# A four-layer graph network on one core: lists of copied edges as 16-bit numbers, eight to a register load, and another split of the copies between ScalarE and VectorE

**Profiler page.** How to read it: one execution, slowest core, us unless ns; L and a number is a source line. 1 busy time by engine, 2 the same in 40 slices (tenths; PEclk the granted TensorE clock), 3 DMA queues, 4 the chain that set the end, 5 groups by cost and what they waited for, 6 DMA issues and landing times.

```text
span 8326.6 us, 191591 instructions
## 1 busy us (share of the span) xinstructions
PE 5254.7 (63%) x25470; PEld 4327.8 (52%) x25470; DVE 3975.1 (48%) x21682; ACT 3882.3 (47%) x26451; POOL 6148.5 (74%) x6461
## 2 busy tenths in 40 slices
PE   6888888888343444344333344434469999899988
PEld 5667676767333333333333333333357777777776
DVE  5555555556555555555544444444452333333333
ACT  5666666665555555555555555555541111111111
POOL 6777777775677777777677777777757777777776
PEclk9999999999999999999999999999985666666665
DMA  3222222221333333333222222222234444444444
GB/s 85 55 56 55 55 55 55 55 55 46 85 82 85 85 82 84 83 84 84 65 41 41 41 41 41 41 41 41 41 88 116 118 117 117 117 114 119 116 117 95
DMA packets 539428, 623.29 MB, mean 75 GB/s; under 512 B 247040, under 2 KB 422913, under 8 KB 538113
## 3 DMA queue, kind: packets, MB, share of 16 engines
q0 software_dynamic: 203008, 312.23, 19.1%
q1 hardware_dynamic: 335193, 296.80, 12.4%
q10 hardware_dynamic: 112, 4.92, 0.3%
HBM read 588.73 MB, written 24.58 MB: 74 GB/s over the span
## 4 chain that ended last, share of the span: by engine, by line
POOL 53%; issue 24%; PE 10%; ACT 4%; DVE 3%; ACTq 2%; DMA 2%; DVEq 1%; POOLq 1%; SPq 0%
POOL gat L526 53%; ACT cols L839 3%; PE ps L596 2%; ACTq L827 2%; PE ps L603 2%; PE pre L678 1%; DVE cols L990 1%; PE pre L681 1%; DVEq L978 1%; PE pre L628 1%; PE ps L652 1%; PE pre L619 1%; DMA gat<-in_x,idx 1%; ACT msg L870 1%; PE pre L603 0%
## 5 line engine op out<-in xcount | busy, mean ns | idle before, releaser
L596 PE MATMUL ps<-hot,msg 128*96 128x64 f32 x9984 | 1778.0, 355 | 1110.4 <-DVE nodes_b L1015 613.2
L839 ACT ACTIVATE cols<-nodes_a 96x1 f32 x16640 | 1991.8, 194 | 967.2 <-issue 961.1
L596 PEld LDWEIGHTS ps<-hot,msg 128*96 128x96 f32 x9984 | 1628.5, 264 | 1322.9 <-DVE nodes_b L1015 674.2
L526 POOL DMA_INDIRECT gat<-tab_a,idx x1664 | 1586.7, 954 | 516.6 <-issue 497.3
L526 POOL DMA_INDIRECT gat<-tab_h,idx x1560 | 1525.4, 978 | 485.5 <-issue 474.4
L526 POOL DMA_INDIRECT gat<-in_x,idx x1560 | 1486.0, 953 | 501.5 <-issue 462.5
L526 POOL DMA_INDIRECT gat<-tab_x,idx x1560 | 1485.3, 952 | 498.4 <-issue 471.9
L990 DVE COPY cols<-nodes_a 96x1 f32 x9984 | 1202.4, 150 | 771.0 <-issue 770.1
L596 PE MATMUL ps<-hot,gat 128*96 128x64 f32 x3328 | 633.1, 372 | 1116.9 <-DMA gat<-tab_x,idx 680.4
L839 ACT ACTIVATE cols<-nodes_b 96x1 f32 x8320 | 999.6, 194 | 610.8 <-issue 608.4
L596 PEld LDWEIGHTS ps<-hot,gat 128*96 128x96 f32 x3328 | 568.4, 275 | 1209.7 <-issue 978.1
(11 more groups left out here) (121 smaller groups left out, 3758.8 us busy)
## 6 DMA issues: line engine op xcount, KB each, us to landing
attr<-in_attr SPq DMA_DIRECT2D x832, 192.0 KB
drow<-in_dst_rows SPq DMA_DIRECT2D x832, 64.0 KB
attr<-in_attr0T SPq DMA_DIRECT2D x416, 64.0 KB
gat<-tab_a,idx POOLq DMA_INDIRECT x1664
gat<-in_x,idx POOLq DMA_INDIRECT x1560
gat<-tab_h,idx POOLq DMA_INDIRECT x1560
gat<-tab_x,idx POOLq DMA_INDIRECT x1560
bwin<-tab_b SPq DMA_DIRECT2D x832, 24.0 KB
```

Of the source, the lines that this page charges most:

```text
L526: pool.indirect_dma_start(out=gat[:, to, j * D:(j + 1) * D], out_offset=None, in_=table, in_offset=bass.IndirectOffsetOnAxis(ap=idx[:, ind ...
L596: mm = pe.matmul(ps[b][0:D, 0:WIN], lhs[:, j * D:(j + 1) * D], hot[:, g.slot(4), j * WIN:(j + 1) * WIN], start=(j == 0), stop=(j == J - 1))
L839: ins = act.activation(cols[0:D, column(place):column(place) + 1], XT[l][:, bass.ds(node, 1)], ACT.Identity)
```

**Old kernel.**

- time, median of 3 runs: 8333.7 us (8331.37 to 8350.49)
- profiled execution: 8328.5 us, span 8326.6 us
- busy: PE, DVE, ACT, POOL: 5254.7, 3975.1, 3882.3, 6148.5 us (63, 48, 47, 74%)
- chain that ended last: POOL 53%, issue 24%, PE 10%, ACT 4%, DVE 3%
- gathers of layers 0, 1, 2, 3: 1560, 1560, 1560, 1664; mean busy 953, 978, 952, 954 ns
- column copies: ScalarE, VectorE: 24960 (194 ns each), 14976 (150 ns each)
- start of layers 1, 2, 3, about: 2.1, 4.15, 6.15 ms

**Computes.**

```python
# layer 0
msg  = relu(x[src] + edge_attr_32 @ We + be)
h    = x + segment_sum(msg, dst)
h    = relu(h @ W1 + b1) @ W2 + b2;  batch norm, relu
# layer 1
h    = gelu(x @ W_pre + b_pre)
y    = x + segment_sum(h[src] * edge_attr_96, dst)
out  = y + gelu(gelu(y @ W1 + b1) @ W2 + b2)
# layer 2
h    = segment_sum(x[src], dst) + (1 + eps) * x
h    = relu(h @ W1 + b1) @ W2 + b2;  batch norm, relu
# layer 3
e    = relu(concat(x[src], x[dst]) @ Wm1 + bm1) @ Wm2 + bm2
m    = segment_sum(e * edge_attr_96, dst)
out  = relu(concat(x, m) @ Wu1 + bu1) @ Wu2 + bu2
```

**Modification.** Ahead of the layers, the kernel reads the source numbers of all 26 copied groups with one DMA, VectorE converts them to 16-bit numbers, and a second DMA stores them to HBM as one contiguous row per lap. In the laps a list is loaded from that row. A register load takes eight numbers where it took four. ScalarE copies 384 columns of a lap (24 at a position, with 3 loads) where it copied 320 (20, with 5 loads), and VectorE copies 128 (8, with 1 load) where it copied 192 (12, with 3 loads).

```diff
-QUAD = 4
-QUADS = GE // QUAD
-ACT_QUADS = 80
+OCTET = 8
+OCTETS = GE // OCTET
+ACT_OCTETS = 48
...
-    return [range(QUAD * q, QUAD * (q + 1)) for q in mine]
+    return [range(OCTET * q, OCTET * (q + 1)) for q in mine]
...
+        lists_dram = nc.dram_tensor("lists_dram", (LAPS, GE), U16, kind="Internal").ap()
...
-        src_list = sb("src_list", [1, GE], I32)
+        src_list = sb("src_list", [1, GE], U16)
...
+        lists_in = nrm[0:LAPS, :, :].rearrange("p b e -> p (b e)")[:, 0:GE].bitcast(I32)
+        lists_out = nrm[0:LAPS, :, :].rearrange("p b e -> p (b e)")[:, GE:GE + GE // 2].bitcast(U16)
...
-                group = g.uses(LAP).value(LAP * J, (LAP - 1) * J)
-                for first, last in [(0, ACT_QUADS), (ACT_QUADS, QUADS)]:
-                    half = (last - first) // 2
-                    rows = slice(first + h * half, first + (h + 1) * half)
-                    sp.dma_start(src_list[:, QUAD * rows.start:QUAD * rows.stop].rearrange("a (p j) -> a p j", j=J),
-                                 a["src_cols"][rows, bass.ds(group, J)].unsqueeze(0)).then_inc(list_loaded[h], 16)
+                for first, last in [(0, ACT_OCTETS), (ACT_OCTETS, OCTETS)]:
+                    half = (last - first) // 2 * OCTET
+                    at = slice(OCTET * first + h * half, OCTET * first + (h + 1) * half)
+                    sp.dma_start(src_list[:, at], lists_dram[bass.ds(g.uses(LAP).value(), 1), at]
+                                 ).then_inc(list_loaded[h], 16)
...
             sp.dma_start(dst_cols_tmp, a["dst_cols"]).then_inc(dst_loaded, 16)
+
+            last_groups = a["src_cols"].rearrange("p (l e) -> l p e", l=LAPS)[:, :, (LAP - 1) * J:LAP * J]
+            sp.dma_start(lists_in.rearrange("l (p j) -> l p j", j=J), last_groups).then_inc(lists_read, 16)
...
             for g in range(SLOTS):
                 load_attributes(0, Step(g), True)
+
+            sp.wait_ge(lists_cast, 1)
+            sp.dma_start(lists_dram[:, :], lists_out).then_inc(lists_stored, 16)
+            sp.wait_ge(lists_stored, 16)
...
             dve.tensor_tensor(span[0:GP, :], hi[0:GP, :], lo[0:GP, :], ALU.subtract).then_inc(bounds_found, 1)
 
+            dve.wait_ge(lists_read, 16)
+            dve.tensor_copy(lists_out, lists_in).then_inc(lists_cast, 1)
             dve.memset(attr[DE:DE + 1, :, :], 1.0)
...
-                def node_numbers(quad):
+                def node_numbers(octet):
                     _, nodes = nc.values_load_multi_w_load_instructions(
-                        src_list[0:1, quad.start:quad.stop], engines=(mybir.EngineType.Activation,),
+                        src_list[0:1, octet.start:octet.stop], engines=(mybir.EngineType.Activation,),
...
-                mine = edges_copied(position, LAP, 0, ACT_QUADS)
+                mine = edges_copied(position, LAP, 0, ACT_OCTETS)
                 following = node_numbers(mine[0])
-                for quad, after in zip(mine, mine[1:] + [None]):
+                for octet, after in zip(mine, mine[1:] + [None]):
                     nodes, following = following, node_numbers(after) if after else None
-                    for place, node in zip(quad, nodes):
+                    for place, node in zip(octet, nodes):
```

More of the change, by code:

```diff
@@ L7 @@
 I32 = mybir.dt.int32
+U16 = mybir.dt.uint16
 ALU = mybir.AluOpType
@@ L195, in build @@
         w = sb("w", [P, WCOLS])
+        lists_in = nrm[0:LAPS, :, :].rearrange("p b e -> p (b e)")[:, 0:GE].bitcast(I32)
+        lists_out = nrm[0:LAPS, :, :].rearrange("p b e -> p (b e)")[:, GE:GE + GE // 2].bitcast(U16)
+        assert NP < 1 << 16
         XT = [nodes_a, nodes_a, nodes_b, nodes_b]
@@ L229, in build @@
         weights_loaded = sem("weights_loaded")
+        lists_read = sem("lists_read")
+        lists_cast = sem("lists_cast")
+        lists_stored = sem("lists_stored")
         dst_loaded = sem("dst_loaded")
@@ L976, in copy_columns, with node_numbers @@
                     dve.nop(nofuse=True)
-                def node_numbers(quad):
+                def node_numbers(octet):
                     _, nodes = nc.values_load_multi_w_load_instructions(
-                        src_list[0:1, quad.start:quad.stop], engines=(mybir.EngineType.DVE,),
+                        src_list[0:1, octet.start:octet.stop], engines=(mybir.EngineType.DVE,),
                         min_val=0, max_val=NP - 1,
@@ L982, in node_numbers @@
                     return nodes
-                mine = edges_copied(position, LAP, ACT_QUADS, QUADS)
+                mine = edges_copied(position, LAP, ACT_OCTETS, OCTETS)
                 following = node_numbers(mine[0])
-                for quad, after in zip(mine, mine[1:] + [None]):
+                for octet, after in zip(mine, mine[1:] + [None]):
                     nodes, following = following, node_numbers(after) if after else None
-                    for place, node in zip(quad, nodes):
+                    for place, node in zip(octet, nodes):
                         ins = dve.tensor_copy(cols[0:D, column(place):column(place) + 1],
@@ L1000, in build_hot @@
                                   ALU.is_equal).then_inc(hot_ready, 1)
-            firsts = [None] * QUAD
+            firsts = [None] * 4
             def add_window(l, g):
-                if g.slot(QUAD) == 0:
+                if g.slot(4) == 0:
                     _, firsts[:] = nc.values_load_multi_w_load_instructions(
-                        first_i[0:1, bass.ds(g.value(), QUAD)], engines=(mybir.EngineType.DVE,),
+                        first_i[0:1, bass.ds(g.value(), 4)], engines=(mybir.EngineType.DVE,),
                         min_val=0, max_val=N,
                         skip_runtime_bounds_check_because="the least of a group's dst, which are 0 to N")
-                first = firsts[g.slot(QUAD)]
+                first = firsts[g.slot(4)]
                 dve.wait_ge(seg_done, g.value(1, l * G + 1))
```

**Estimate beforehand.** GpSimd was taken to bound the three layers at 75 to 77 us a lap, with no gain per lap; 8333.7 + 10 us for turning the lists = 8344, taken as 8342 us for a slightly calmer lap, 8 chances in 10 for 8315 to 8375.

**Effect.** Slower: a run takes 51.7% more time than it did.

The kernel became slower by half: 12641.26 us (median of 4, 12638.44 to 12647.72) against 8332.53 us before (median of 4), ratio 1.5173, 95% interval 1.5154 to 1.5191. The profiled execution of the kernel after has a span of 12645.8 us.

The account below looks back on a forecast made before the run.

Parts of the forecast that it names:

- GpSimd bounds the three layers: Layers that the change touches: GpSimd's gathers take 1.25 to 1.29 us each, 75 to 77 us a lap of 60, unchanged.
- Nothing per lap: Laps of the three layers: no gain, because ScalarE and VectorE run beside GpSimd and stay under its 75 us.
- A load of eight costs what a load of four does: ScalarE's register loads: about 0.33 us each, so 3 loads for 5 save 0.66 us a position.
- The worst case that was priced: ScalarE's register loads: one of eight costs twice one of four, a position takes 4.46 us, the kernel about 8650 us.
- ScalarE gets 24 copies for 20: ScalarE at each position: four more copies at about 0.10 us each add 0.40 us.
- Both engines stay under GpSimd's 75 us: ScalarE takes 3.47 us a position, 55.5 us a lap; VectorE drops to 8 copies and 1 load; both under 75 us.
- Turning the lists costs 10 us at the start: Ahead of the layers: reading 3328 pieces of 16 B over 16 engines takes about 10 us.
- all of it on the path: Ahead of the layers: the whole 10 us delays the kernel, as the reads share the queue whose bounds are waited for.
- The 49 ns a packet: Queue of the bounds, ahead of the layers: time taken for one packet, applied to the 3328 pieces of the lists.
- The way to the other side: ScalarE's loads of eight at twice one of four: lap some 79 us, 78 laps 4 us longer, about 8650 us; slower: 0.16.

**Why the prediction was wrong.**

The measured cause: a register load of eight 16-bit numbers takes 1714 ns on ScalarE where one of four 32-bit numbers took 308. ScalarE runs three of them at a position, that is for each group of a lap, and becomes the engine that sets the lap: 133.0 us for 75.2 in layer 0, and over the 78 laps of the three layers that copy columns nearly all of the 4309 us. With eight 32-bit numbers to a load and all else as in the change the kernel took 8365 us (8319 before, on the same chip); with the 16-bit type put back on the very same words in SBUF, 12652 us.

Step by step:

- **GpSimd bounds the three layers, a lap of 60 gathers takes 75 us, and the change can gain nothing per lap.** Right for the kernel before and for the lists alone: with the lists turned ahead of the layers but 32-bit loads of four and the old split, the kernel took 8321 us beside 8319. It was the reason to expect no gain, and no protection against a loss: the other engines had only the slack up to those 75 us. "Nothing per lap" was a little too strong for layer 1, which became 23 us shorter in the kernel with eight 32-bit numbers to a load.

- **A load of eight costs what a load of four does, 0.33 us, or at worst twice that.** This is the step that failed. From four to eight numbers a load costs by the number, and at either count by its type. On ScalarE, in ns:

| in a load | 32-bit | 16-bit |
|---|---|---|
| four numbers | 308 | 882 |
| eight numbers | 546 | 1714 |
| each number beyond four | 59.5 | 208 |

  The last line is the difference of the two above, over four. VectorE shows the same: 342 and 596, 944 and 1827 ns, so 63.5 and 221 a number. Even for 32-bit numbers one load of eight (546) saves only 70 ns over two loads of four (616). The worst case that was priced, a doubled load, assumed the quick type; the real load was 5.6 times the old one. Nothing in the trace of before shows a 16-bit load, so the term rested on no row of its own kind, and its range should have been much wider than a factor of two. The Trainium skill, "Runtime: NRT & Kernel Launch", section "Instruction fetch mechanics", says that a TENSOR_LOAD costs about 200 ns per register even in bulk. The page speaks of registers loaded from HBM; by its figure eight registers would be 1.6 us, an estimate. Here, from SBUF, eight 16-bit numbers took 1.71 us, near that, and eight 32-bit ones 0.55 us, far from it, so the measurement decides. The Trainium skill, "DMA: Bandwidth & Descriptors", section "Latency and other measured facts", gives about 600 ns as the floor of a tensor_load; the trace of before has 6240 of them on ScalarE with a median of 308 ns, and disagrees.

- **ScalarE gets 24 copies for 20, at 0.10 us each.** Right in size: the copies take 2.4 us of a position. With loads of four 32-bit numbers and the new split a position took 4.46 us, which is the 3.73 of before, 0.40 for four more copies and 0.33 for one more load of four.

- **Both engines stay under GpSimd's 75 us.** Wrong, and not only for the 16-bit loads. In layer 0 a lap can be measured between two successive writes of the turned columns into `gat` by ScalarE. Two such writes before, then two after:

```profile
937.89 0.49 ACT L848 ACTIVATE gat<-ps 128x384 f32<-128x384 f32 x1 [1.70 <-PE ps L652]
...
1013.05 0.49 ACT L848 ACTIVATE gat<-ps 128x384 f32<-128x384 f32 x1 [1.70 <-PE ps L652]
```

```profile
1106.71 0.49 ACT L864 ACTIVATE gat<-ps 128x384 f32<-128x384 f32 x1 [1.70 <-PE ps L668]
...
1239.61 0.49 ACT L864 ACTIVATE gat<-ps 128x384 f32<-128x384 f32 x1 [1.70 <-PE ps L668]
```

  In the kernels in which ScalarE sets it, the lap is 16 positions (as measured from relu to relu) and some 10.5 us more:

| kernel | position, us | x 16 | lap, us | rest | time, us |
|---|---|---|---|---|---|
| before | 3.73 | 59.7 | 75.2 | GpSimd's lap | 8332.5 |
| eight 32-bit, new split | 4.16 | 66.6 | 77.4 | 10.8 | 8364.7 |
| four 32-bit, new split | 4.46 | 71.4 | 81.6 | 10.2 | 8648.4 |
| eight 16-bit, new split (the change) | 7.66 | 122.6 | 133.0 | 10.4 | 12641.3 |
| four 16-bit, new split | 7.90 | 126.4 | 136.9 | 10.5 | 12961.0 |

  (The two kernels with 32-bit loads and the one with four 16-bit numbers were timed beside 8319.3 us of the kernel before.) If the rest was the same before the change, ScalarE needed 59.7 + 10.5 = 70.2 us of a 75.2 us lap: an estimated 5 us were free, not the 15.5 that the positions alone leave. The traces bear that out roughly. ScalarE's waits ahead of its relus and of the node chunk's first step, from 500 to 1500 us, before and then with loads of four 32-bit numbers and the new split (us in total, times, longest):

```profile
ACT msg L870 <- DVE raw L1147: 55.9, 47, 2.7
...
ACT buf_b L806 <- PE pre L619: 21.8, 13, 1.7
ACT msg L870 <- issue: 7.6, 3, 2.7
```

```profile
ACT msg L885 <- issue: 30.5, 12, 2.7
```

  That is 6.4 us a lap before and 2.5 us where ScalarE sets the lap, so about 4 us of the lap of before were ScalarE's to give.

  So the split 384/128 could be free only if the loads of a position came to about 1.5 us in sum, half a microsecond for each of three: (75.2 - 10.5) / 16 = 4.04 us for a position, less the 2.52 us that are not loads in the kernel with eight 32-bit numbers. That is an estimate; the 546 ns measured there were just above it, and the three of 1714 ns far. With 32-bit loads of four the split costs 4.0% alone. What the "rest" holds was not taken apart; that it is nearly the same in four kernels, 10.2 to 10.8 us, is what the table shows.

- **Where the time lies.** The first gathers of the layers 1, 2 and 3 start at 2106.5, 4130.3 and 6197.1 us before and at 3611.3, 7009.8 and 10515.6 us after: 1505 us more in layer 0, 1375 in layer 1, 1439 in layer 2 and 1 us in layer 3, which copies no columns: 4320 us, as the profiled spans differ by 4319 (the medians by 4309). From the laps, 26 x (133.0 - 75.2) = 1503 us for layer 0. Of layers 1 and 2 one lap each was measured after, 130.6 and 131.5 us, beside 77.0 to 77.6 and 74.5 to 75.8 before.

- **Turning the lists costs 10 us at the start, all of it on the path.** Four times too large: the loads of the bounds started 2.6 us later. What failed is "all of it on the path". The bounds are stored only when VectorE has found them, and SyncE, which issues these transfers, had time to spare until then. Its waits in the first 60 us, before and after:

```profile
SPq L406 <- DVE span L935: 12.1, 1, 12.1
```

```profile
SPq L418 <- DVE span L951: 3.9, 1, 3.9
```

  With the read of the lists in the queue, SyncE's issue of the weights behind it took 8.80 us for 0.43, and yet the store of the bounds started at 15.73 us for 15.61. The other 2.5 us came after it, between that store and the loads. The 49 ns a packet were a mean over a queue whose packets hold 885 bytes on average, where the pieces of the lists hold 16; what such a piece takes was not measured. In the kernel that had only the turned lists no cost could be told from noise.

- **The way to the other side**, a load of eight at twice a load of four and 8650 us, named the right term and the right engine, but priced it from the only form of load that the trace had. The kernel with loads of four 32-bit numbers and the new split is that case, with two loads of four in place of each load of eight: a position took the 4.46 us of that sum and the kernel 8648 us. That the total came so near is partly luck: the sum put 4 us on each of the 78 laps, 312 us, and the extra was 171 us in layer 0, 39 in layer 1 and 104 in layer 2.

**What to carry to other kernels.**

Between four and eight numbers a register load is paid mostly by the number, and by its type: before a list is narrowed or a load widened, measure one load of the new form, for its bytes say nothing (eight 16-bit numbers are as many bytes as four 32-bit ones, and took 5.6 times as long). An engine that is busy for 47% of the span, and for 62% of layer 0, can have 7% of slack left there; loads, branches and address work are "issue", so take its lap from the distance between two instructions that recur, and compare that with the lap of the engine that leads. A change to an engine beside the bottleneck has a one-sided risk: little to win until the leader gets faster, all to lose as soon as the slack is used up.

**What the runs showed of the hardware that was not expected.**

- Loading registers from SBUF: 59.5 ns for each 32-bit number beyond four on ScalarE and 63.5 on VectorE, but 208 and 221 ns for each such 16-bit number. Below four these figures need not hold: SyncE's load of a single 32-bit number took 268 ns. Packed at 2 bytes or alone in a 4-byte word, eight 16-bit numbers take the same (1714 and 1713 ns).
- VectorE's load of the same eight numbers takes 1827 ns where ScalarE's takes 1714 (596 and 546 for 32-bit).
- Fewer copies on VectorE went with slightly shorter gathers in layer 1. With 12 copies a position and with 8, the page's groups of GpSimd (the kernel with four 32-bit numbers and the old split, then the one with eight and the new split) read

```profile
L541 POOL DMA_INDIRECT gat<-tab_h,idx x1560 | 1522.6, 976 | 485.7 <-issue 475.0 <-DMA idx<-in_src_cols 10.7
```

```profile
L541 POOL DMA_INDIRECT gat<-tab_h,idx x1560 | 1502.6, 963 | 485.6 <-issue 475.0 <-DMA idx<-in_src_cols 10.5
```

and their first to last gather took 1996.7 and 1976.7 us. That is 20 us of 8320. With loads of four 32-bit numbers in both kernels and only the split changed, the mean fell too, from 976 to 958 ns, so the wider loads aren't needed for it; whether it is VectorE's fewer copies, its fewer loads or the longer waits of GpSimd in that kernel was not separated.
